# Causal masks added by TensorE instead of VectorE, and the last turn's probability sums moved from GpSimd to VectorE

## What was changed

The mask for the maxima shrinks to one 128 x 128 block, and both masks are bf16. Where a product of the maxima or of the scores touches the diagonal, TensorE follows it with a second matmul into the same PSUM block, identity times mask, and VectorE's two masking operations and the semaphore between VectorE and ScalarE go. The addition of probabilities becomes a function of the engine; in the last turn (i == 2 * G - 1) VectorE runs it for both halves, in all other turns GpSimd does as before.

```diff
--- before.py
+++ after.py
@@ -584,8 +584,8 @@
     rdenom = sb("rdenom", [P, C])
     attnT = sb("attnT", [P, 2, C])
     go = sb("go", [P, 1])
-    mask_keys = sb("mask_keys", [P, C], BF16)
-    mask_queries = sb("mask_queries", [P, P])
+    mask_keys = sb("mask_keys", [P, P], BF16)
+    mask_queries = sb("mask_queries", [P, P], BF16)
 
     scoresT = [ps(f"scoresT{u}", [P, 2, C]) for u in range(2)]
     outT = ps("outT", [P, C])
@@ -605,7 +605,6 @@
     neg_max_made = sem("neg_max_made")
     max_rows_in = [sem(f"max_rows_in{u}") for u in range(2)]
     scoresT_made = sem("scoresT_made")
-    scoresT_masked = sem("scoresT_masked")
     probs_made = sem("probs_made")
     values_made = sem("values_made")
     probs_added = sem("probs_added")
@@ -624,8 +623,6 @@
     STEPS = [(c, j, max(c * C, j * P), (c + 1) * C - max(c * C, j * P))
              for c in range(NC) for j in range((c + 1) * C // P)]
     NS = len(STEPS)
-    DIAGONAL = [j * P >= c * C for c, j, _, _ in STEPS]
-    ND = sum(DIAGONAL)
 
 
     SCORES = [(h, t, k0, min(C, (t + 1) * P - k0)) for h in range(GH) for t in range(QT)
@@ -674,6 +671,21 @@
         if before:
             return before[-1], 0
         return [r for r in range(NS) if PROBS_SLOT[r] == PROBS_SLOT[s]][-1], 1
+
+    def added_by_vector(i, c):
+
+        return i == 2 * G - 1
+
+    def add_probs(eng, i, s):
+
+        c, j, q0, nq = STEPS[s]
+        if j == 1:
+            eng.wait_ge(values_made, i * NS + FIRST_STEP[c] + 1)
+        else:
+            eng.wait_ge(probs_added, i * NA + ADDS[s] - 1)
+        eng.wait_ge(probs_made, i * 2 * NS + 2 * s + 2)
+        eng.tensor_tensor(sums_at(s), sums_at(s), probs[:, PROBS_SLOT[s], :, 0:nq], ALU.add
+                          ).then_inc(probs_added, 1)
 
     def sums_at(s):
 
@@ -818,8 +830,7 @@
             pool.memset(out, value).then_inc(masks_made, 1)
             pool.wait_ge(masks_made, n + 1)
 
-        last = mask_keys[:, C - P:C]
-        pool.affine_select(out=last, in_=last, compare_op=ALU.is_ge,
+        pool.affine_select(out=mask_keys[:, :], in_=mask_keys[:, :], compare_op=ALU.is_ge,
                            fill=MASKED, base=0, pattern=[[-1, P]], channel_multiplier=1
                            ).then_inc(masks_made, 1)
         pool.wait_ge(masks_made, 6)
@@ -850,15 +861,8 @@
         def attend_slot(i, b, g, s, slot):
             if (s, slot) == ATTN_AT:
                 normalise(i, 0)
-            if s < NS and slot == 2 and STEPS[s][1] > 0:
-                c, j, q0, nq = STEPS[s]
-                if j == 1:
-                    pool.wait_ge(values_made, i * NS + FIRST_STEP[c] + 1)
-                else:
-                    pool.wait_ge(probs_added, i * NA + ADDS[s] - 1)
-                pool.wait_ge(probs_made, i * 2 * NS + 2 * s + 2)
-                pool.tensor_tensor(sums_at(s), sums_at(s), probs[:, PROBS_SLOT[s], :, 0:nq], ALU.add
-                                   ).then_inc(probs_added, 1)
+            if s < NS and slot == 2 and STEPS[s][1] > 0 and not added_by_vector(i, STEPS[s][0]):
+                add_probs(pool, i, s)
 
         def finish(i, b, g):
             normalise(i, NC - 1)
@@ -903,8 +907,12 @@
                         pe.wait_ge(masks_made, 7)
                     for k in range(3):
                         pe.wait_ge(stack_in[b][k], stacked(i, b, k))
+                diagonal = k0 + nk == (t + 1) * P
                 mm = pe.matmul(bank[:, 0:nk], q_stack[b][0:3 * HD, h, t * P:(t + 1) * P],
-                               k_stack[b][0:3 * HD, h, k0:k0 + nk], start=True, stop=True)
+                               k_stack[b][0:3 * HD, h, k0:k0 + nk], start=True, stop=not diagonal)
+                if diagonal:
+                    mm = pe.matmul(bank[:, nk - P:nk], identb[:, :], mask_keys[:, :],
+                                   start=False, stop=True)
             else:
                 pe.wait_ge(neg_max_made, i * 3 + 3)
                 mm = pe.transpose(bank[0:GH * QT, 0:P], neg_max_parts[:, c, :, :].rearrange("p h t -> p (h t)"),
@@ -958,8 +966,12 @@
                 pe.wait_ge(probs_made, i * 2 * NS + max(2 * s + hp - 1, 0))
             for h2 in range(2):
                 h = hp * 2 + h2
+                diagonal = j * P >= c * C
                 mm = pe.matmul(scoresT[hp][:, h2, 0:nq], k_stack[b][0:3 * HD + 2, h, j * P:(j + 1) * P],
-                               q_stack[b][0:3 * HD + 2, h, q0:q0 + nq], start=True, stop=True)
+                               q_stack[b][0:3 * HD + 2, h, q0:q0 + nq], start=True, stop=not diagonal)
+                if diagonal:
+                    mm = pe.matmul(scoresT[hp][:, h2, 0:P], identb[:, :], mask_queries[:, :],
+                                   start=False, stop=True)
             mm.then_inc(scoresT_made, 1)
 
         turns(pe, prepare, attend_slot, finish, 0)
@@ -998,10 +1010,7 @@
             if s < NS and slot < 2:
                 c, j, q0, nq = STEPS[s]
                 hp = slot
-                if DIAGONAL[s]:
-                    act.wait_ge(scoresT_masked, i * 2 * ND + 2 * sum(DIAGONAL[:s]) + hp + 1)
-                else:
-                    act.wait_ge(scoresT_made, i * 2 * NS + 2 * s + hp + 1)
+                act.wait_ge(scoresT_made, i * 2 * NS + 2 * s + hp + 1)
                 user, ago = slot_user(s)
                 if ago == 0 or later(i, 1):
                     if STEPS[user][1] == 0:
@@ -1058,14 +1067,8 @@
                     if later(i, 1):
                         dve.wait_ge(neg_max_made, i * 3)
                 dve.wait_ge(work_made, n + 1)
-                if k0 + nk == (t + 1) * P:
-                    dve.tensor_tensor_reduce(
-                        out=work[u][:, 0:nk], in0=work[u][:, 0:nk], in1=mask_keys[:, C - nk:C], scale=-1.0,
-                        scalar=3.0e38, op0=ALU.add, op1=ALU.min,
-                        accum_out=part_max[:, k0 // C, h, t:t + 1]).then_inc(work_free[u], 1)
-                else:
-                    dve.tensor_reduce(part_max[:, k0 // C, h, t:t + 1], work[u][:, 0:nk], AX_X, ALU.max,
-                                      negate=True).then_inc(work_free[u], 1)
+                dve.tensor_reduce(part_max[:, k0 // C, h, t:t + 1], work[u][:, 0:nk], AX_X, ALU.max,
+                                  negate=True).then_inc(work_free[u], 1)
                 if c == NSC - 1:
 
                     freed(dve, *(NUMBER[i, ("s", c - k)] for k in range(NB)))
@@ -1095,11 +1098,8 @@
             dve.reciprocal(rdenom[:, cols], rdenom[:, cols]).then_inc(rdenom_made, 1)
 
         def attend_slot(i, b, g, s, slot):
-            if s < NS and slot < 2 and DIAGONAL[s]:
-                dve.wait_ge(scoresT_made, i * 2 * NS + 2 * s + slot + 1)
-                block = scoresT[slot][:, :, 0:P]
-                dve.tensor_tensor(block, block, mask_queries[:, :].unsqueeze(1).to_broadcast([P, 2, P]), ALU.add
-                                  ).then_inc(scoresT_masked, 1)
+            if s < NS and slot == 2 and STEPS[s][1] > 0 and added_by_vector(i, STEPS[s][0]):
+                add_probs(dve, i, s)
             if slot in (1, 3):
                 k = (s - DENOM_AT[0] - 1) * 2 + slot // 2
                 if 0 <= k < RQ:
```

## The program it belongs to

```python
q, k, v = jnp.split(jnp.einsum('btc,fc->btf', x, W_qkv), 3, axis=-1)   # each to (B, 16, T, 32)
att = jnp.einsum('bhqd,bhkd->bhqk', q, k) / jnp.sqrt(jnp.float32(D))
causal = jnp.tril(jnp.ones((T, T), dtype=bool))
att = jnp.where(causal[None, None], att, -jnp.inf)
att = jax.nn.softmax(att, axis=-1)
out = jnp.einsum('bhqk,bhkd->bhqd', att, v)
```

## Where the time went without the edit

| | |
|---|---|
| time, median of 3 | 994.58 us (993.8 to 996.81) |
| the profiled execution: its time, its span | 988.3 us, 986.5 us |
| PE busy | 751.1 us (76%) |
| DVE busy | 682.1 us (69%) |
| POOL busy | 541.4 us (55%) |
| ACT busy | 415.9 us (42%) |
| mean granted TensorE clock | 0.919 |

### Profiler output for the unedited kernel

One profiled execution on the slowest core, in us unless ns is written; L12 is line 12 of the kernel. 1 busy time (PEld: TensorE's weight loads), 2 busy tenths in 40 slices (PEclk: granted clock), 3 DMA queues, 4 the chain that ended last, 5 costly groups with the idle time before them and its releaser, 6 DMA issues. The chain is left out here.

```text
span 986.5 us, 11463 instructions
## 1 busy us (share of the span) xinstructions
PE 751.1 (76%) x3670; PEld 429.8 (44%) x3685; DVE 682.1 (69%) x1412; ACT 415.9 (42%) x613; POOL 541.4 (55%) x383
## 2 busy tenths in 40 slices
PE   2554555788889898898888898986727889888864
PEld 0222224556455465464554554643214445544431
DVE  3999994372965836738649467495213999999993
ACT  2333332105425235235153352543414677777753
POOL 3968854104746727647549385584741256555542
PEclk9999999859989789799899998997759899999996
DMA  6334452506023042050150320660004111120000
GB/s 194 86 99 142 141 171 76 128 2 160 0 58 94 11 119 54 12 131 9 30 154 12 78 63 13 168 263 8 12 27 144 43 57 52 54 65 22 23 21 33
DMA packets 43822, 74.70 MB, mean 76 GB/s; under 512 B 9453, under 2 KB 20871, under 8 KB 43639
## 3 DMA queue, kind: packets, MB, share of 16 engines
q1 hardware_dynamic: 38375, 59.85, 20.5%
q0 software_dynamic: 5392, 14.16, 5.7%
HBM read 31.63 MB, written 16.92 MB: 49 GB/s over the span
## 5 line engine op out<-in xcount | busy, mean ns | idle before, releaser
L860 POOL TENSOR_TENSOR attn_probs<-attn_probs 128x2048 f32<-128x2048 f32 (+3 forms) x80 | 259.6, 3244 | 128.4 <-ACT attn_probs L1012 73.6
L1012 ACT ACTIVATE attn_probs<-attn_scoresT 128x1024 f32<-128x1024 f32 (+1 forms) x192 | 149.6, 811 | 194.6 <-DVE attn_scoresT L1101 139.7
L906 PE MATMUL attn_work<-attn_k_stack,attn_q_stack 96*128 96x512 f32 (+3 forms) x384 | 143.9, 441 | 29.2 <-DVE attn_part_max L1062 13.0
L884 PE MATMUL attn_work<-xT,attn_w 128*128 128x512 f32 x576 | 150.8, 417 | 1.3 <-DVE attn_w L1052 1.3
L1062 DVE CUSTOM_DVE_ANT_0 attn_work<-attn_work,attn_mask_keys 128x128 f32<-128x128 f32 (+3 forms) x256 | 122.0, 499 | 26.5 <-PE attn_work L906 26.1
L884 PEld LDWEIGHTS attn_work<-xT,attn_w 128*128 128x128 f32 x576 | 115.1, 203 | 34.9 <-issue 9.8
L906 PEld LDWEIGHTS attn_work<-attn_k_stack,attn_q_stack 96*128 96x128 f32 x384 | 77.3, 207 | 119.6 <-DVE attn_part_max L1062 47.8
L961 PE MATMUL attn_scoresT<-attn_q_stack,attn_k_stack 98*128 98x512 f32 (+3 forms) x384 | 107.6, 374 | 20.7 <-ACT attn_probs L1012 19.8
L1453 PE MATMUL feed_gu<-xT,feed_xT 128*128 128x352 bf16 x512 | 84.1, 319 | 24.9 <-DVE feed_gu_sb L1357 24.9
L1101 DVE TENSOR_TENSOR attn_scoresT<-attn_scoresT,attn_mask_queries 128x256 f32<-128x256 f32 x128 | 54.2, 434 | 65.3 <-PE attn_scoresT L961 65.2
L923 PE MATMUL attn_outT<-attn_probs,attn_v 128*32 128x512 f32 (+3 forms) x768 | 91.3, 552 | 5.8 <-ACT attn_out_copy L1025 3.3
(11 more groups left out here) (115 smaller groups left out, 1156.6 us busy)
## 6 DMA issues: line engine op xcount, KB each, us to landing
attn_q_stack<-attn_qk SPq DMA_DIRECT2D x96, 128.0 KB, 2.5
attn_k_stack<-attn_qk POOLq DMA_DIRECT2D x64, 128.0 KB, 4.7
h_scratch<-prep_hid SPq DMA_DIRECT2D x16, 256.0 KB, 2.1
attn_k_stack<-attn_qk SPq DMA_DIRECT2D x32, 128.0 KB, 3.9
attnT_scratch<-attn_attnT SPq DMA_DIRECT2D x16, 256.0 KB, 2.6
feed_attn_in<-attnT_scratch SPq DMA_DIRECT2D x16, 256.0 KB, 2.8
feed_h_in<-h_scratch SPq DMA_DIRECT2D x16, 256.0 KB, 3.1
out_dram<-feed_y SPq DMA_DIRECT2D x16, 256.0 KB, 2.0
```

The costliest lines, as they stand in the source:

```text
L860: pool.tensor_tensor(sums_at(s), sums_at(s), probs[:, PROBS_SLOT[s], :, 0:nq], ALU.add).then_inc(probs_added, 1)
L884: mm = pe.matmul(bank[:, :], w[:, y, wp, kc, :], xT[:, xp, kc, b * S + c * C:b * S + (c + 1) * C], start=(m == 0 and kc == 0), stop=(m == ...
L906: mm = pe.matmul(bank[:, 0:nk], q_stack[b][0:3 * HD, h, t * P:(t + 1) * P], k_stack[b][0:3 * HD, h, k0:k0 + nk], start=True, stop=True)
L1012: act.activation(probs[:, PROBS_SLOT[s], hp * 2:hp * 2 + 2, 0:nq], scoresT[hp][:, :, 0:nq], ACT.Exp, scale=SM_SCALE).then_inc(probs_made, 1)
```

## Forecast, written ahead of the run

The prediction took GpSimd's additions to hold up the last turn and TensorE nearly to bound the other turns. Its terms, -13 + 32 - 18 - 7 = -6 us, gave 988 us, range 966 to 1014 us.

## On the chip

The edit saved 2.5% of the run time.

The kernel after the change takes 968.43 us (967.15 to 970.39) against 994.19 us before: a ratio of 0.9747, 95% interval 0.9708 to 0.9787, 25.8 us. The spans of the two profiled executions, 986.5 and 965.4 us, differ by 21.1 us: the profiled execution of the kernel before was quicker than its median.

The account below looks back on a forecast made before the run.

Parts of the forecast that it names:

- The last turn: Attention's last turn: exponentials wait for GpSimd's additions of probabilities; moving these to VectorE, less the reciprocals queued there, gives -13 us.
- The mask matmuls: Other seven attention turns: 64 added mask matmuls each on TensorE, at 0.071 us apiece, cost +32 us.
- The relief of VectorE: Seven attention turns: VectorE loses its masking, so TensorE's idle time before the maxima's products is won, -18 us.
- The clock: Seven attention turns: fewer pauses of TensorE lose the granted clock less often, 1 us a turn, -7 us.
- The rival, 1017 us: Each mask matmul exposes the next weight load, 0.12 us or more; clock gives nothing; adds 22 + 7 us; slower: 0.35.

## Review

### Why the direction was right and the size too small

The forecast was 988 us, the measured time 968.43 us (ratio 0.9747, interval 0.9708 to 0.9787). The main cause: VectorE had masked the scores between TensorE and ScalarE, in its fixed order among other work, and is relieved of that. With mask matmuls on TensorE the kernel took 1003.91 us while VectorE masked as well and 976.11 us when it did not, with the rest of the work the same. The gain shows in two places. In the last turn of the attention VectorE could add the probabilities without holding the scores up only with the masks gone from it, which brought that turn from 67.0 to 53.4 us. In the seven middle turns (456.1 us before, 442.9 after) the added matmuls use up nearly all of the relief at the same granted clock, and the turns came out shorter because TensorE's mean clock was higher, 0.977 against 0.934.

- **The last turn, forecast -13 us: right, -13.6 us, but not by the additions alone.** The forecast priced the additions by a VectorE row at 1.19 ns an element; they took 2.29 us for 2048, 1.12 ns. It named the reciprocals as what shares the engine, not the masks. With the additions alone moved, the masks waited behind additions and reciprocals: ScalarE sat 5.30 us before one pair of exponentials, TensorE 4.61 us, the turn took 64.6 us and the kernel 994.32 us, no gain. With the masks alone moved, GpSimd's additions (36.34 us busy) kept the turn at 65.5 us. Separately the two parts save 2.4 and 1.5 us in this turn, together 13.6. Some of that seems to go with the clock: the same code of this turn took 56.2 us at 0.69, in a kernel that left the maxima's mask on VectorE, and 53.4 us at 0.79.
- **The mask matmuls, forecast +32 us over seven turns: the term most wrong.** It took 71 ns from a run of short bf16 products as the price of each, and all of it as lengthening the turn. With the matmuls added and VectorE's masking left in place, a turn at the clock 0.97 took 65.0 us instead of 62.9, 33 ns for each of 64 matmuls, and seven turns lengthened by 10.9 us. With VectorE relieved, a like turn at 0.97 took 62.65 us with them and 59.1 us with no mask at all, 55 ns each; a turn with a little more work took 66.75 and 64.9 us at 0.95, 29 ns each. Seven turns thus pay 13 to 25 us (an estimate from these two differences). TensorE had 7.6 us of a turn in which it was idle, and 5.1 us with the matmuls added (64.99 us less 59.88 us busy): part of the work seems to have gone into its gaps. The busy column misleads in the other direction: it gives each mask matmul 233 ns. The Trainium skill (Trainium Kernel Development and Optimization, Performance Expectations) warns that matmul busy time is a bad metric because matmuls are pipelined; the 29 to 55 ns against 233 ns agree.
- **The relief of VectorE, forecast -18 us: right in size, wrong in place.** With all masking left out, the seven turns fell by 18.5 us (to 437.6 us) at an unchanged mean clock (0.933 against 0.934). The forecast took it from TensorE's waits for the reduction of the maxima. With no mask these stayed (14.4 us, 14.0 before). What fell was TensorE's wait for each turn's last maximum, from 3.0 to 1.6 us each time, and its wait for the exponentials, from 6.8 to 1.2 us. They go with the scores' mask: with only the maxima's mask on TensorE they stood at 18.0 and 6.8 us over six turns (18.2 and 6.8 before), and the kernel took 988.86 us (ratio 0.9949); with only the scores' mask there, the first was 9.7 us and the second gone. In the changed kernel the first was 9.2 us, and about half of its fall is that VectorE's last addition of a turn took 0.46 us instead of 1.18.
- **The clock, forecast -7 us: of the right sign, too small.** At the same clock, relief and matmuls nearly cancel: like turns at 0.97 took 62.9 us before and 62.65 us after, turns with a little more work at 0.95 took 66.6 and 66.75 us. So nearly all of the 13.2 us that the middle turns gained goes with the clock (an estimate from these rows). The same code shows what the clock is worth: a like turn of the changed kernel took 62.65 us at 0.97 and 61.0 us at 1.00, the upper of the two levels throughout; one of the kernel before took 62.9 us at 0.97 and 65.6 us at 0.88. Over whole executions it was 0.933 to 0.944 in four runs of the change and 0.894 to 0.922 in 26 of the kernel before. Why it rose is open: with the matmuls and no relief the middle turns' mean was 0.957, with relief and no matmuls 0.933, with both 0.977 and 0.980.
- **The rival, 1017 us, in which a mask matmul costs 0.12 us or more,** is excluded by the 29 to 55 ns measured.

For the middle turns the forecast's terms were +32 - 18 - 7 = +7 us, and the measured sum is -13.2 us: matmuls less relief about nothing instead of +14, and the clock about -13 instead of -7. The first stretch and the feed stage, at nothing in the forecast, came out 3.7 and 2.0 us longer in the profiled executions.

### What to carry to other kernels

Look for an engine that handles data between two others in a fixed order: a short operation there can cost its place in the queue rather than its length, and an identity matmul that accumulates into the same PSUM block can remove the hand-over for tens of nanoseconds each (29 to 55 here). Price a small addition to TensorE from a turn with and without it at the same granted clock, not from its busy time, and with the rest of the change in place: the same matmuls cost 33 ns each while VectorE still held TensorE up, and 55 ns when it did not. Compare turns at the same clock before crediting a gain to the work that was moved: here the middle turns gained 13.2 us, and at the same clock almost nothing. Before moving work onto an engine, ask what that engine's present work will then wait behind: here two moves gained 1.5 and 2.4 us of a turn singly and 13.6 us together.

### What the runs showed of the hardware

Additions of VectorE and GpSimd with two SBUF inputs held each other up. In the kernel before, at the end of a turn (GpSimd's addition, then VectorE's of 32 elements, from two timelines):

```profile
671.08 1.26 POOL L860 TENSOR_TENSOR attn_probs<-attn_probs 128x512 f32<-128x512 f32 x1 [0.45 <-ACT attn_probs L1012]
```

```profile
671.21 1.18 DVE L1074 TENSOR_TENSOR attn_neg_max<-attn_part_max 128x32 f32<-128x32 f32 x1
```

VectorE's addition, which took 0.19 us at the end of the first stretch with GpSimd idle, took 1.18 us and ended at 672.39 us, just after GpSimd's ended at 672.34. In the changed kernel GpSimd's addition began 0.86 us before VectorE's instead of 0.13; VectorE's took 0.46 us, and again it ended, at 662.15, just after GpSimd's (662.09):

```profile
660.83 1.26 POOL L687 TENSOR_TENSOR attn_probs<-attn_probs 128x512 f32<-128x512 f32 x1 [1.04 <-ACT attn_probs L1021]
```

```profile
661.69 0.46 DVE L1077 TENSOR_TENSOR attn_neg_max<-attn_part_max 128x32 f32<-128x32 f32 x1
```

It went the other way too, in the changed kernel, where VectorE's addition of 2048 elements ran from 695.28 us and took 2.23 us:

```profile
695.28 2.23 DVE L687 TENSOR_TENSOR attn_probs<-attn_probs 128x2048 f32<-128x2048 f32 x1
695.45 3.19 POOL L858 TENSOR_TENSOR attn_attnT<-attn_out_copy,attn_rdenom 128x512 f32<-128x512 f32 x1 [25.68 <-DVE attn_rdenom L1098]
```

GpSimd's product of 128x512, 1.26 us elsewhere, took 3.19 us; it ended 1.13 us after VectorE's addition did. The Trainium skill (GPSIMD Engine Reference, Specifications) states that the two engines share SBUF interfaces, with contention when a VectorE instruction has two SBUF inputs; the trace agrees, and in these three places the one that started later ended only after the other, however short it was. The same page (Engine selection) puts two-input work on GpSimd at about twice VectorE's time; here 4.56 us against 2.29 us for 128x2048.
